# Shared expert: the left-over gate and up channels as one tile of 128 channels over 256 tokens

## What was changed

The 64 left-over gate channels and the 64 left-over up channels become one 128-channel tile over all 256 tokens. It is computed in the gate stage, into columns 256 to 511 of the gate's bank: gate channels on partitions 0 to 63, up channels on partitions 64 to 127. The up stage computes only its full tile. A new VectorE operation, `hidden_rest`, multiplies the two halves of the tile; it is listed after the denominators of the attention, and it, no longer `gated`, frees the gate's bank. Tanh, the gated product and the fp16 split of the hidden values cover 512 columns where they covered 384; the rows 64 to 127 of the left-over hidden columns are zeros, written once. The router, gate and up weights come as one matrix with one transfer. The padded down weights have two parts where they had three. The counts of the semaphores follow.

```diff
@@ -78,11 +78,15 @@
 
 def padded(w):
 
-    out = np.zeros((P, 3, H), np.float32)
+    out = np.zeros((P, 2, H), np.float32)
     out[:, 0] = w[0:P]
     out[0:64, 1] = w[P:P + 64]
-    out[64:P, 2] = w[P:P + 64]
     return out
+
+
+def columns(sg, su, gate):
+
+    return np.concatenate([sg[:, 0:P], su[:, 0:P], sg[:, P:P + 64], su[:, P:P + 64], gate], axis=1)
 
 
 class Step:
...
@@ -200,11 +204,11 @@
         x2_hi = sb("x2_hi", [P, 2, T], F16)
         x2_lo = sb("x2_lo", [P, 2, T], F16)
 
-        th = sb("th", [P, T + P])
-        t1 = sb("t1", [P, T + P])
-        hs = sb("hs", [P, T + P])
-        hs_hi = sb("hs_hi", [P, T + P], F16)
-        hs_lo = sb("hs_lo", [P, T + P], F16)
+        th = sb("th", [P, 2 * T])
+        t1 = sb("t1", [P, 2 * T])
+        hs = sb("hs", [P, 2 * T])
+        hs_hi = sb("hs_hi", [P, 2 * T], F16)
+        hs_lo = sb("hs_lo", [P, 2 * T], F16)
         y = [sb(f"y{i}", [P, 2, H]) for i in range(2)]
         gneg = sb("gneg", [P, 2])
         gsum = sb("gsum", [P, 2])
...
@@ -355,9 +359,7 @@
             sp.dma_start(x_all[:, 2:4, :], x_d[1]).then_inc(sem("x_in1"), 16)
             sp.dma_start(x_all[:, 4:6, :], x_d[2]).then_inc(sem("x_in"), 16)
             sp.dma_start(wo_s[:], wo.rearrange("(c p) m -> p c m", p=P)).then_inc(sem("s_in"), 16)
-            for i, (w, m) in enumerate(((wsg, 192), (wsu, 192), (wg, 64))):
-                sp.dma_start(s_raw[:, :, 192 * i:192 * i + m],
-                             w.rearrange("(c p) m -> p c m", p=P)).then_inc(sem("s_in"), 16)
+            sp.dma_start(s_raw[:], ws.rearrange("(c p) m -> p c m", p=P)).then_inc(sem("s_in"), 16)
             sp.dma_start(wsd_s[:], wsd).then_inc(sem("s_in"), 16)
 
             sp.wait_ge(sem("zeroed"), 1)
...
@@ -548,21 +550,15 @@
                                        wo_s[:, c, :], start=c == 0, stop=c == 1)
                 mm.then_inc(sem("wo"), 1)
 
-            def shared_up(b, p, use, first):
+            def shared_up(b, p, use, *firsts):
 
                 bank_free(pe, b, use)
                 pe.wait_ge(sem("x2tr_read"), b + 1)
-                for c in range(2):
-                    cols = slice(first, first + P)
-                    split3(g_bank(use)[:, 0:T], (s_hi[:, c, cols], s_lo[:, c, cols]), (x2_hi[:, c, :], x2_lo[:, c, :]), c == 0, c == 1)
-
-                cols = slice(first + P, first + P + 64)
-                for c in range(2):
-                    for w, xx in ((s_hi, x2_hi), (s_lo, x2_hi), (s_hi, x2_lo)):
-                        for t in range(2):
-                            mm = pe.matmul(g_bank(use)[64 * t:64 * t + 64, T:T + P], w[:, c, cols], xx[:, c, 128 * t:128 * t + 128],
-                                           start=c == 0 and w is s_hi and xx is x2_hi, stop=c == 1 and xx is x2_lo,
-                                           tile_position=(0, 64 * t), skip_group_check=True)
+                for i, first in enumerate(firsts):
+                    for c in range(2):
+                        cols = slice(first, first + P)
+                        mm = split3(g_bank(use)[:, T * i:T * i + T], (s_hi[:, c, cols], s_lo[:, c, cols]), (x2_hi[:, c, :], x2_lo[:, c, :]),
+                                    c == 0, c == 1)
                 mm.then_inc(sem(use), 1)
 
             def shared_down(b, p, t):
...
@@ -570,8 +566,9 @@
                 if t == 0:
                     pe.wait_ge(sem("hs_lo"), b + 1)
                 o = g_bank(f"so{t}")[:, 0:H]
-                for part, cols in ((0, slice(128 * t, 128 * t + 128)), (1 + t, slice(T, T + P))):
-                    mm = split3(o, (hs_hi[:, cols], hs_lo[:, cols]), (wd_hi[:, part, :], wd_lo[:, part, :]), part == 0, part > 0)
+                for part in range(2):
+                    cols = slice(T * part + 128 * t, T * part + 128 * t + 128)
+                    mm = split3(o, (hs_hi[:, cols], hs_lo[:, cols]), (wd_hi[:, part, :], wd_lo[:, part, :]), part == 0, part == 1)
                 mm.then_inc(sem(f"so{t}"), 1)
 
             def gate(b, p):
...
@@ -607,9 +604,9 @@
                                            start=t == 0, stop=t == 1, tile_position=(0, 64 * half), skip_group_check=True)
                 mm.then_inc(sem("cmp"), 1)
 
-            ORDER = ((1, x_transposes), (0, scores, 0), (-3, count_before), (-2, shared_up, "sg", 0),
+            ORDER = ((1, x_transposes), (0, scores, 0), (-3, count_before), (-2, shared_up, "sg", 0, 2 * P),
                      (-1, attention_transposes, 0), (0, scores, 1), (-1, attention_transposes, 1),
-                     (-2, shared_up, "su", 192), (1, project_q), (1, project_k), (-2, gate), (0, values, 0),
+                     (-2, shared_up, "su", P), (1, project_q), (1, project_k), (-2, gate), (0, values, 0),
                      (-1, normalised_transposes), (0, values, 1), (0, scores, 2), (1, variances), (-1, output_projection),
                      (1, variance_transposes), (0, scores, 3), (1, project_v), (0, values, 2), (-2, shared_down, 0),
                      (-2, shared_down, 1), (-1, x2_transposes), (0, values, 3), (-3, compact))
...
@@ -755,7 +752,7 @@
             def shared_tanh(b, p):
                 act.wait_ge(sem("sg"), b + 1)
                 need(act, sem("sg_read"), b)
-                act.activation(th[:], g_bank("sg")[:, 0:T + P], ACT.Tanh, scale=0.5).then_inc(sem("th"), 1)
+                act.activation(th[:], g_bank("sg")[:], ACT.Tanh, scale=0.5).then_inc(sem("th"), 1)
 
             def hidden_high(b, p):
                 act.wait_ge(sem("su_read"), b + 1)
...
@@ -836,7 +833,8 @@
             pool.memset(before[0][:], 0.0).then_inc(sem("setup"), 1)
             pool.memset(table[:].rearrange("p g b e -> p (g b e)"), 0.0).then_inc(sem("setup"), 1)
             pool.memset(both[:], 0.0).then_inc(sem("setup"), 1)
-            pool.wait_ge(sem("setup"), 8)
+            pool.memset(hs[:], 0.0).then_inc(sem("setup"), 1)
+            pool.wait_ge(sem("setup"), 9)
             pool.memset(w_mean[:], 0.0).then_inc(sem("ready"), 1)
 
             def digit_tables():
...
@@ -1076,13 +1074,20 @@
             def gated(b, p):
 
                 dve.wait_ge(sem("th"), b + 1)
-                dve.scalar_tensor_tensor(t1[:], th[:], 1.0, g_bank("sg")[:, 0:T + P], ALU.add, ALU.mult).then_inc(sem("sg_read"), 1)
+                need(dve, sem("hs_lo"), b)
+                dve.scalar_tensor_tensor(t1[:], th[:], 1.0, g_bank("sg")[:], ALU.add, ALU.mult).then_inc(sem("t1"), 1)
+
+            def hidden_rest(b, p):
+
+                plain_wait(dve, sem("ready"), b + 1)
+                need(dve, sem("t1"), b + 1)
+                dve.scalar_tensor_tensor(hs[0:64, T:2 * T], t1[0:64, T:2 * T], 0.5, g_bank("sg")[64:P, T:2 * T],
+                                         ALU.mult, ALU.mult).then_inc(sem("sg_read"), 1)
 
             def hidden_shared(b, p):
                 dve.wait_ge(sem("sg_read"), b + 1)
                 dve.wait_ge(sem("su"), b + 1)
-                need(dve, sem("hs_lo"), b)
-                dve.scalar_tensor_tensor(hs[:], t1[:], 0.5, g_bank("su")[:, 0:T + P], ALU.mult, ALU.mult).then_inc(sem("su_read"), 1)
+                dve.scalar_tensor_tensor(hs[:, 0:T], t1[:, 0:T], 0.5, g_bank("su")[:, 0:T], ALU.mult, ALU.mult).then_inc(sem("su_read"), 1)
 
             def negative_max(b, p):
                 dve.wait_ge(sem("gate"), b + 1)
...
@@ -1169,7 +1174,7 @@
                 tb = table[:].rearrange("p g b e -> p (g b e)")
                 dve.tensor_tensor(tb, tb, g_bank("cmp")[:, 0:256], ALU.add).then_inc(sem("cmp_read"), 1)
 
-            ORDER = ((1, x_low), (2, moments1), (-3, positions), (2, variance1), (-2, gated), (-1, denominators),
+            ORDER = ((1, x_low), (2, moments1), (-3, positions), (2, variance1), (-2, gated), (-1, denominators), (-2, hidden_rest),
                      (2, eps1), (-1, invert_denominators), (-1, divide), (-2, hidden_shared), (2, normalise1),
                      (1, low, "q", q_hl), (-3, add_before), (-2, negative_max), (-3, digits), (1, low, "k", k_hl),
                      (-2, softmax_sum), (-3, short_digits), (-3, one_hots), (-2, weights), (-2, top8), (-1, residual),
...
```

More of the change, by code:

```diff
@@ L117, in plain_wait, with block_kernel @@
         eng.wait_ge(ready, 1)
-def block_kernel(nc, x, wq, wk, wv, wo, gamma, beta, wg, wgu, wdn, wsg, wsu, wsd, const, out):
+def block_kernel(nc, x, wq, wk, wv, wo, gamma, beta, wgu, wdn, ws, wsd, const, out):
     with ExitStack() as ctx:
@@ L162, in block_kernel @@
         s_lo = sb("s_lo", [P, 2, 448], F16)
-        wsd_s = sb("wsd_s", [P, 3, H])
-        wd_hi = sb("wd_hi", [P, 3, H], F16)
-        wd_lo = sb("wd_lo", [P, 3, H], F16)
+        wsd_s = sb("wsd_s", [P, 2, H])
+        wd_hi = sb("wd_hi", [P, 2, H], F16)
+        wd_lo = sb("wd_lo", [P, 2, H], F16)
         st1 = sb("st1", [P, 2, 6])
@@ L630, in _ @@
             body(Step(0, 0))
-            pe.wait_ge(sem("s_in"), 16 * 5)
+            pe.wait_ge(sem("s_in"), 16 * 3)
             body(Step(1, 1))
```

(16 more changed lines are left out.)

## The program it belongs to

```python
x = x + attn(layernorm(x))                     # (16, 256, 256)
xf = layernorm(x)                              # tokens x 256
scores = softmax(xf @ gate_w.T)                # 64 experts, top 6, capacity 64
routed = ...                                   # gather, expert, weighted scatter-add
shared = silu(xf @ shared_gate_w.T) * (xf @ shared_up_w.T) @ shared_down_w.T   # 192 hidden channels
out = x + routed + shared
```

## The kernel as it stood

| | |
|---|---|
| time, median of 3 executions | 519.54 us (517.68 to 520.93) |
| the profiled execution: time / span | 518.2 us / 516.5 us |
| granted TensorE clock, mean over the span | 0.943 of full speed |
| pipeline, 66 to 370 us: PE / DVE / ACT / POOL busy | 283.6 / 238.0 / 206.7 / 106.3 of 304.0 us |
| granted TensorE clock from 66 to 370 us | 0.99 |
| between pipeline and experts, 370 to 400 us: PE busy | 17.0 of 30.0 us |
| experts, 400 to 516.5 us: PE busy | 96.3 of 116.5 us |

### One profiled run, no edit

One profiled execution on the slowest core, in us unless ns is written; L12 is line 12 of the kernel. 1 busy time (PEld: TensorE's weight loads), 2 busy tenths in 40 slices (PEclk: granted clock), 3 DMA queues, 4 the chain that ended last, 5 costly groups with the idle time before them and its releaser, 6 DMA issues.

```text
span 516.5 us, 13434 instructions
## 1 busy us (share of the span) xinstructions
PE 436.7 (85%) x4704; PEld 300.1 (58%) x4704; DVE 353.6 (68%) x1138; ACT 281.1 (54%) x689; POOL 209.0 (40%) x267
## 2 busy tenths in 40 slices
PE   1666989999999999999999999977646999999970
PEld 0443666776766767667767667654433666666640
DVE  4645467878888878888888887766744566666620
ACT  1255566866857867768568578662212344444430
POOL 2025333442433324334424433431007167777544
PEclk9988899999999999999999999998755899999995
DMA  6424428446335245164263663913424689954422
GB/s 198 144 85 143 126 86 255 131 130 208 97 116 162 100 154 162 60 195 123 86 200 95 196 211 124 298 53 109 139 92 117 192 217 276 261 124 82 66 34 32
DMA packets 76789, 73.31 MB, mean 142 GB/s; under 512 B 6110, under 2 KB 68424, under 8 KB 76744
## 3 DMA queue, kind: packets, MB, share of 16 engines
q1 hardware_dynamic: 70600, 64.22, 39.6%
q0 software_dynamic: 6144, 8.51, 9.0%
HBM read 47.26 MB, written 26.38 MB: 143 GB/s over the span
## 4 chain that ended last, share of the span: by engine, by line
PE 62%; ACT 11%; DVE 9%; issue 7%; POOL 5%; DMA 3%; SPq 1%; POOLq 0%; DVEq 0%; ACTq 0%
PE bank L688 8%; PE bank L428 6%; PE bank L473 5%; PE bank L663 5%; ACT a_sq L712 5%; PE bank L460 5%; PE bank L430 5%; PE bank L429 5%; PE bank L485 4%; PE bank L676 3%; PE bank L547 3%; PE bank L563 3%; POOL rs L883 2%; ACT tok_hot L770 2%; PE bank L445 2%
## 5 line engine op out<-in xcount | busy, mean ns | idle before, releaser
L870 POOL TENSOR_SCALAR_AFFINE_SELECT a_sq<-a_sq 128x512 f32<-128x512 f32 x128 | 81.5, 648 | 180.6 <-ACT a_sq L712 178.2
L712 ACT ACTIVATE a_sq<-bank 128x384 f32<-128x384 f32 x256 | 107.5, 510 | 15.9 <-PE bank L446 15.5
L688 PE MATMUL bank<-v_w,a_sq 128*128 128x256 f32 x160 | 42.1, 394 | 6.3 <-ACT v_w L814 6.3
L428 PE MATMUL bank<-x_hi,w_hi 128*128 128x256 f16 x128 | 37.6, 293 | 5.2 <-DVE x_lo L986 2.8
L460 PE MATMUL bank<-a_sq,v_w 128*32 128x256 f32 x512 | 40.9, 391 | 0.4 <-POOL a_sq L870 0.4
L753 ACT CAST x_hi<-bank 128x512 f16<-128x512 f32 x16 | 9.4, 586 | 52.5 <-PE bank L473 52.5
L429 PE MATMUL bank<-x_hi,w_lo 128*128 128x256 f16 x128 | 37.4, 292 | 0.0
L430 PE MATMUL bank<-x_lo,w_hi 128*128 128x256 f16 x128 | 37.2, 291 | 0.0
L688 PEld LDWEIGHTS bank<-v_w,a_sq 128*128 128x128 f32 x160 | 28.0, 191 | 14.8 <-issue 12.4
L925 POOL DMA_INDIRECT out_x<-v_w,idx_s x16 | 25.1, 1571 | 23.7 <-ACT v_w L824 19.5
L547 PE MATMUL bank<-wo_s,o_nt 128*128 128x256 f32 x128 | 33.2, 404 | 1.2 <-ACT o_nt L743 1.2
(11 more groups left out here) (196 smaller groups left out, 1282.6 us busy)
## 6 DMA issues: line engine op xcount, KB each, us to landing
k_stack_d<-k_hl SPq DMA_DIRECT2D x32, 256.0 KB, 2.5
q_st<-q_stack_d SPq DMA_DIRECT2D x32, 256.0 KB, 3.2
k_st<-k_stack_d SPq DMA_DIRECT2D x16, 512.0 KB, 4.5
w_gu<-in_wgu SPq DMA_DIRECT2D x16, 384.0 KB, 4.5
rows_d<-row SPq DMA_DIRECT2D x16, 320.0 KB, 3.0
x_all<-in_wgu SPq DMA_DIRECT2D x12, 384.0 KB, 3.9
x_all<-in_x SPq DMA_DIRECT2D x16, 256.0 KB, 4.8
q_stack_d<-q_hl SPq DMA_DIRECT2D x16, 256.0 KB, 2.1
```

Of the source, the lines that this page charges most:

```text
L428: pe.matmul(o, w[0], xx[0], start=first, stop=False)
L688: mm = pe.matmul(SUM[i], same[q % 2][j][:, 128 * i:128 * i + 128], e_o[k % 4], start=i == j and i % 2 == 0, stop=j == GROUP - 1, skip_grou ...
L712: sq = act.activation(a_sq[:, h % 8, :], S_BANK[h % 4][:, 0:384], ACT.Square)
L870: m = pool.affine_select(out=a, in_=a, pattern=[[0, 2], [0, 2], [1, P]], compare_op=ALU.is_ge, fill=0.0, base=0, channel_multiplier=-1)
```

## Expected

TensorE was taken to set the pace, busy 283.6 of 304.0 us; a later query projection outweighed its saved products, and sixteen batches at +0.45 us gave +7 us: 526.5 us, range 520.5 to 531.0.

## Measured

Change in run time: +0.94%.

| | before | after |
|---|---|---|
| time, median of 20 executions | 520.16 us (514.78 to 522.15) | 524.92 us (521.12 to 527.92) |
| ratio, 95% interval | | 1.0094 (1.0068 to 1.0120) |
| the profiled execution: time / span | 518.2 / 516.5 us | 527.9 / 526.2 us |
| granted TensorE clock, mean over the span | 0.943 | 0.938 |

The changed kernel is slower by 4.8 us, 0.94%.

The account below looks back on a forecast made before the run.

Parts of the forecast that it names:

- The direction and the mechanism: Query projection on TensorE: held by the gate's bank release and by VectorE's division, it starts 0.4 to 0.55 us later per batch.
- two waits: Up projection stalls 0.8 to 0.9 us for the gate's release; query projection waits for the division, slipped by 0.2 plus 0.35 us.
- TensorE's saving: Gate and up projections: 64-wide pairs vanish, -0.5 us, gate projection grows 0.15 to 0.2; TensorE alone -0.3 to -0.4 us a batch.
- The step ahead of the new operation: VectorE's second denominator waits for the second attention transpose, comes 0.2 us later behind the longer gate projection, and takes 0.17 us.
- the longer product: Gated product on VectorE grows from 0.55 to about 0.72 us, partly hidden by VectorE's idle time.
- The sum: Whole kernel: sixteen batches at +0.45 us give +7 us, 526.5 us; slower by over 1% had chance 0.65.
- The term per batch: Each batch of the pipeline stage becomes 0.45 us longer.
- The rival: New operation finds operands early or its stall leaves the later 0.7 us row wait: 513 us; faster by over 1% had 0.08.

## Review

### Why the prediction was right or wrong

**The cause.** The change is slower by 4.8 us (ratio 1.0094, 1.0068 to 1.0120) because it puts one new VectorE operation of 0.42 us ahead of the attention division, and the query projection on TensorE waits for that division in every batch. On VectorE the chain is: gated product, the attention's two denominators, the new operation (the product of the left-over gate and up channels), reciprocal, division; the division frees the PSUM bank that the query projection writes. With one unused VectorE operation of the same size and in the same place, the kernel before took 526.98 us where it takes 520.58 (ratio 1.0117, 1.0065 to 1.0169). With the operation left out of the changed kernel the time was that of before (520.79 us, ratio 0.9997, 0.9971 to 1.0023). The 0.13 us by which the gated product grew is not part of the cause: it stayed in that kernel, and the query projection started only 0.03 us later than before.

**The direction and the mechanism: right.** The forecast said that the query projection would start 0.4 to 0.55 us later in each batch. Counted from the tanh of the shared gate, it starts after 2.94 us instead of 2.51, 0.43 later, and a batch takes 20.81 us instead of 20.37. It also said that two waits would end at about the same point, the up projection's for the gate's bank, which the new operation now frees, and the query projection's for the division. Both were seen: the up projection waits 0.72 us (0.8 to 0.9 forecast), and the weights of the query projection behind it then still wait 0.24 us for the division. With the first wait taken away by freeing the bank early, 0.58 us of wait came back ahead of the query projection, and the kernel took 523.97 us. So the late release of the gate's bank alone is not the cause.

The changed kernel holds the bank while VectorE still reads columns of it that the up projection doesn't write. The Trainium skill, page "PSUM — Partial Sum Buffer", section "PSUM bank collisions raise a hardware error", has the rule for this: PSUM is to be guarded by bank and group of 32 partitions, not by address. No run here shows it, as none let the two meet.

**TensorE's saving: too small in the forecast, and of no use.** 0.3 to 0.4 us a batch were forecast; TensorE's list became 0.49 us shorter (gate projection 1.20 to 1.31 us, up projection 1.27 to 0.67). The forecast began from TensorE as the engine that sets the pace, and set this saving against the stall. In this stretch of the batch it doesn't count: with the added operation left out and tanh and gated product narrow, TensorE alone had its shorter list and the batch took 20.41 us, against 20.37 before, and the kernel 519.48 us against 520.64 (ratio 0.9983, 0.9960 to 1.0006); the time turned into a wait of 0.45 us for the division. The saved products lie between the second transpose of the attention and the query projection, a stretch that VectorE's second denominator, reciprocal and division fill anyway.

The size was off because of the change between 64-wide and full-width tiles: before, 0.20 us lay between the last full product and the first pair (234.01 to 234.21), where full products follow each other by 0.11. This agrees with the Trainium skill, page "TensorEngine Tiling (Array Packing)", section "Key Properties", that a change of tiling mode drains TensorE. The forecast counted that gap with the six full products of the up projection (0.76 us), which without pairs behind them take 0.67; in the gate projection too the gap went, so it grew by 0.11 us and not by 0.15 to 0.2.

**The step ahead of the new operation: wrong in its reason.** The forecast had the second denominator wait for the second transpose, 0.2 us later than before, and from it the division slip by 0.2 plus 0.35 us. It doesn't wait any more: VectorE's idle time ahead of the denominators fell from 3.3 to 0.4 us between 70 and 345 us, because the gated product (0.69 us, 0.55 before) starts later behind a longer tanh (0.62 us, 0.54 before) and ends when the transpose has ended. The division slips by 0.43 us, the new operation's 0.42 and hardly more. The forecast called the longer product partly hidden, which holds: with the operation left out, these longer two moved the query projection by only 0.03 us (2.54 after the tanh, 2.51 before).

**The sum: too large.** +7 us was forecast, +4.8 measured: 0.94%, within 1% of the kernel before, where the forecast had put 0.65 on slower by over 1% and 0.27 on within 1%. The term per batch was right (0.45 forecast, 0.44 in the traces); multiplied by sixteen it gave 7. But only thirteen of the sixteen steps with a shared expert have a query projection behind it, the last three have none: thirteen times 0.44 are 5.7 us. In the two profiled executions the first twelve intervals from tanh to tanh grew by 5.1 us together. The last three, where the pipeline empties, grew by another 2.5, but they scatter (52.6 us before, 55.1 after, 52.8 and 53.5 in the two kernels without the operation), and the profiled execution of the changed kernel is its slowest. What the emptying pipeline adds in the median, and why the whole stays at 4.8 us, is not shown. One difference on record is the granted TensorE clock, averaged over a whole execution: it was 0.942 in the mean of the changed kernel's twenty executions and 0.938 in the mean of eighteen of the kernel before, and a higher clock goes with a shorter time (the changed kernel's five shortest, 521.1 to 521.8 us, had 0.947 to 0.950, the others, 523.4 to 527.9 us, 0.934 to 0.944). Whether that is the reason no run tells.

**The rival.** The strongest way to the other side was that the stall would be taken out of the later wait for the normalised rows, or that the operands would be there early, 513 us. Neither happened. That later wait is 13.3 us in 16 batches in both kernels: the normalised rows come out of the output projection, which lies behind the query projection and comes later with it. And the new operation started right behind the denominators, 1.59 or 1.67 us after the tanh, in the whole steady part.

**Where the operation could stand.** Not ahead of the denominators: 526.90 us, since it must wait for the end of the gated product, which the denominators needn't, and the division slips by another 0.1 us. Behind the division it gained little: the query projection was back at 2.54 us after the tanh, but the hidden values were split later, ScalarE took up the queries later, and the queries' bank came free later; 524.10 us, a batch of 20.61 us. This doesn't condemn the place, as the operation itself was 0.22 us longer there (0.63 us beside GpSimd's masks, 0.41 in its first place), and by an estimate from the batches of that run, where 0.07 us more of it cost 0.06 us, that is about all of what the batch lost against 20.41 us. That kernel also left the gate's bank out of the operation and took both factors from the gated product in SBUF. With its second factor in the gate's bank the operation would hold that bank longer; no run had it so behind the division.

### What to carry to other kernels

A TensorE that is busy 93% of a stage can still be held by another engine in part of it: look at what ends its short waits (before the change, the weights of the query projection waited 0.13 to 0.16 us in every batch, and where the profile names what ended that wait it is the division), and ask of each saved matmul whether it lies behind or ahead of that release. VectorE was busy 78% of this stage, and an operation of 0.42 us cost 0.38 us a batch there, since it stood ahead of a release that TensorE waits for: the place counted, not the share. The 0.49 us of saved products bought nothing for the same reason. To tell a late release from a long list, free the buffer early and leave the operation where it is. And when an operation is moved, look at its own length in the new place before the place is blamed.

### What the runs showed of the hardware

A VectorE product of 64 by 256 fp32 elements with both factors in SBUF took 409 ns (median of 16) in the kernel that only freed the bank early, where GpSimd mostly had nothing to do, and 632 ns (median of 16, 406 to 710) when moved behind the division, to where GpSimd's masks run; with one factor in PSUM it took 423 ns. Of the latter sixteen the two that met an idle GpSimd took 406 and 416 ns, the fourteen beside a mask 606 to 710. In the former kernel a mask began after the product had begun in two batches, and the product took 409 ns all the same. One batch of the kernel with the operation behind the division:

```profile
177.70 0.63 DVE L1084 SCALAR_TENSOR_TENSOR hs<-t 64x256 f32<-64x256 f32 x1
```

```profile
177.42 2.00 POOL L868 TENSOR_SCALAR_AFFINE_SELECT a_sq<-a_sq 128x512 f32<-128x512 f32 x3
```

This agrees with the Trainium skill, page "GPSIMD Engine Reference", section "Specifications", that GpSimd's SBUF interfaces are shared with VectorE and contended by VectorE instructions with two SBUF inputs. By the estimate above, these 0.22 us are about what that kernel lost one stage on.

Halving the partitions didn't halve the time: with one factor in PSUM, 64 by 256 elements took 0.42 us, and 128 by 256 (the product with the up projection in the changed kernel) took 0.41.
